# A whole decoder layer: order of one TensorE product, queues of the first loads, place of VectorE work and of the first weight loads

**Profile.** How to read it: one execution, slowest core, us unless ns; L and a number is a source line. 1 busy time by engine, 2 the same in 40 slices (tenths; PEclk the granted TensorE clock), 3 DMA queues, 4 the chain that set the end, 5 groups by cost and what they waited for, 6 DMA issues and landing times.

```text
span 1667.8 us, 23533 instructions
## 1 busy us (share of the span) xinstructions
PE 1518.8 (91%) x6698; PEld 664.3 (40%) x6698; DVE 1032.3 (62%) x2007; ACT 883.1 (53%) x1157; POOL 481.0 (29%) x856
## 2 busy tenths in 40 slices
PE   3889999899999998869898999999998799999999
PEld 2323323233323332323242433334333366666666
DVE  5687887788888778677675776777675110121210
ACT  1477777677777877615555565565665300222221
POOL 5132433333342424254434362543611000000000
PEclk9899999999999999978999999999999999999999
DMA  4340303030303140333233333423330577000000
GB/s 160 88 108 22 92 31 83 31 83 30 82 30 83 34 107 23 87 99 109 66 110 90 102 93 105 114 78 107 85 84 8 128 202 176 0 25 13 25 13 26
DMA packets 99959, 126.45 MB, mean 76 GB/s; under 512 B 10262, under 2 KB 86486, under 8 KB 98582
## 3 DMA queue, kind: packets, MB, share of 16 engines
q1 hardware_dynamic: 96028, 117.50, 25.6%
q10 hardware_dynamic: 3840, 7.87, 1.9%
HBM read 90.41 MB, written 34.91 MB: 75 GB/s over the span
## 4 chain that ended last, share of the span: by engine, by line
PE 69%; DVE 15%; issue 8%; ACT 6%; DMA 1%; POOL 1%; SPq 1%; DVEq 0%; ACTq 0%; POOLq 0%
PE psum L628 9%; PE psum L771 7%; PE psum L958 7%; PE psum L949 7%; PE psum L745 6%; PE psum L757 4%; DVE SS L1455 4%; PE psum L735 4%; PE psum L896 3%; PE psum L722 3%; PE psum L903 3%; PE psum L599 3%; DVE mx L1585 3%; PE psum L641 3%; PE psum L618 3%
## 5 line engine op out<-in xcount | busy, mean ns | idle before, releaser
L1455 DVE SCALAR_TENSOR_TENSOR SS<-psum,cs,G 128x512 f32<-128x512 f32 x512 | 356.7, 743 | 133.6 <-ACT G L990 108.2
L1585 DVE TENSOR_REDUCE mx<-psum 128x1 f32<-128x512 f32 x480 | 313.1, 688 | 143.0 <-PE psum L745 139.3
L1080 ACT ACTIVATE PP<-psum 128x1024 f32<-128x1024 f32 x256 | 257.6, 1023 | 179.3 <-PE psum L757 168.5
L996 ACT ACTIVATE PP<-SS 128x1024 f32<-128x1024 f32 x256 | 269.2, 1052 | 61.7 <-DVE SS L1455 61.4
L628 PE MATMUL psum<-PP,v 128*64 128x512 f32 x1024 | 281.4, 628 | 13.3 <-ACT PP L996 13.3
L990 ACT ACTIVATE G<-psum,cs 128x512 f32<-128x512 f32 x256 | 175.4, 685 | 103.8 <-PE psum L618 100.9
L745 PE MATMUL psum<-heads 96*128 96x512 bf16 x480 | 173.6, 392 | 15.2 <-DVE mx L1585 11.5
L757 PE MATMUL psum<-heads 99*128 99x512 bf16 x508 | 156.5, 391 | 17.9 <-issue 17.7
L771 PE MATMUL psum<-PP,vx 128*32 128x512 f32 x1024 | 140.7, 622 | 4.7 <-ACT PP L1080 4.7
L1155 ACT ACTIVATE heads<-psum 128x512 f32<-128x512 f32 x64 | 38.2, 597 | 160.5 <-PE psum L949 160.5
L1526 DVE TENSOR_TENSOR xs<-psum,xs 128x512 f32 (+1 forms) x16 | 11.1, 692 | 180.0 <-PE psum L958 180.0
(11 more groups left out here) (208 smaller groups left out, 1973.8 us busy)
## 6 DMA issues: line engine op xcount, KB each, us to landing
scr_xk<-part SPq DMA_DIRECT2D x96, 128.0 KB
heads<-scr_xk SPq DMA_DIRECT2D x32, 384.0 KB, 4.2
heads<-scr_q SPq DMA_DIRECT2D x64, 128.0 KB, 4.2
heads<-scr_k SPq DMA_DIRECT2D x64, 128.0 KB, 4.5
v<-in_mask SPq DMA_DIRECT2D x8, 1024.0 KB, 5.0
sq<-scr_n SPq DMA_DIRECT2D x28, 256.0 KB
scr_k<-part SPq DMA_DIRECT2D x48, 128.0 KB
scr_xq<-part SPq DMA_DIRECT2D x48, 128.0 KB
```

What stands on the lines that cost most here:

```text
L996: nc.scalar.activation(PP[:, kb // 2, 2 * (kb % 2):2 * (kb % 2) + 2], SS[:, kb % 2], ACT.Exp).then_inc(exp_done, 1)
L1080: nc.scalar.activation(PP[:, kb % 2, 2 * p:2 * p + 2], psum[:, 2 * p:2 * p + 2], ACT.Exp, scale=float(XD) ** -0.5).then_inc(xexp_done, 1)
L1455: vec.scalar_tensor_tensor(SS[:, kb % 2, half], PAIR[kb % 2][half][:], cs[:, half, h:h + 1], G[:, kb % 2], ALU.mult, (ALU.add, ALU.subtrac ...
L1585: vec.tensor_reduce(mx[:, i % NB, 4 * g + i // NB:4 * g + i // NB + 1], MAXB[i % 2], AX.X, ALU.max, negate=True).then_inc(m_done, 1)
```

**Old kernel.**

| | before |
|---|---|
| time, median of 3 | 1667.46 us (1667.34 to 1674.51) |
| the profiled execution: time | 1669.61 us |
| the profiled execution: span | 1667.8 us |
| TensorE matmul busy | 1518.8 us (91%) |
| VectorE busy | 1032.3 us (62%) |
| ScalarE busy | 883.1 us (53%) |
| GpSimd busy | 481.0 us (29%) |
| mean granted TensorE clock | 0.964 |

**Computes.**

```python
# self-attention: 8 heads, two score sets of 16 columns each
L1 = einsum('bhnd,bhmd->bhnm', l2norm(q1), l2norm(k1)) * cos_scale
L2 = einsum('bhnd,bhmd->bhnm', l2norm(q2), l2norm(k2)) * cos_scale
G = tanh(delta_gain * (L1 - L2))
A1, A2 = softmax(L1 + G), softmax(L2 - G)
y = einsum('bhnm,bhmd->bhnd', A1 - lambda_full * A2, v)
y = y * rsqrt(mean(y * y, -1) + 1e-5) * subln_weight * 0.5
x = x + y @ Wo.T + bo                      # input is layernorm(x)
# cross-attention: 16 heads of 16 columns
x = x + softmax(Q K^T / 4, masked) V @ w_o.T
# feed-forward: top 32 of 64 primitives of rank 64
vals, idx = top_k(logits, 32); w = softmax(vals)
W1 = einsum('k,kir,kro->io', w, A1[idx], B1[idx])   # 256 x 1024
W2 = einsum('k,kir,kro->io', w, A2[idx], B2[idx])   # 1024 x 256
x = x + gelu(layernorm(x) @ W1) @ W2
```

**Change tried.** It has four parts.

1. In self-attention TensorE issues the difference product of the next tile ahead of the slot's job, and no longer behind it.
2. The transfers that place the first four heads of batch 0 are shared: SyncE issues those of `q`, ScalarE those of `k`.
3. VectorE's lumps are spread: the squares and their sums leave the end of `finish_head` for tiles 5 and 6, the statistics of a batch ahead are made in tiles 9 and 10 (two row blocks each) and no longer all in tile 7, and the normalisation goes from tile 16 to 17.
4. The first four pairs of primitives are loaded during the last batch of cross-attention, between its shifts, three of them weighed in units 10 to 12; and all four first-matrix products stand between the five jobs left of cross-attention, where two stood before.

```diff
@@ sync: transfers
+        def first_heads(engine, kind):
+            h = slice(0, 4)
+            scr, j0 = (scr_q, 0) if kind == "q" else (scr_k, 1)
+            engine.wait_ge(parts_ready, 3)
+            for j, i in ((0, 0), (1, 1)) if kind == "q" else ((0, 0), (1, 1), (2, 0)):
+                engine.dma_start(scr[h, :, j].rearrange("h two d s -> (h two) d s"),
+                                 part16[:, i, 2 * j0, :]).then_inc(scr_written[0], 16)
+            engine.wait_ge(scr_written[0], 80)
+            for half in range(2):
+                for i in range(2):
+                    p0 = 64 * half + 32 * i
+                    rows = scr[h, half] if kind == "q" else scr[h, half, i:i + 2]
+                    engine.dma_start(heads[p0:p0 + 32, j0, h], rows.rearrange("h j d s -> (j d) h s")
+                                     ).then_inc(heads_ready[0], 16)
...
             def spread_first_heads():
-                for c in range(KC):
-                    sp.wait_ge(parts_ready, 1 + 2 * c + 2)
-                    write_heads(c)
-                    sp.wait_ge(scr_written[c], 80)
-                    place_heads(0, c)
+                first_heads(sp, "q")
+                sp.wait_ge(parts_ready, 5)
+                write_heads(1)
+                sp.wait_ge(scr_written[1], 80)
+                place_heads(0, 1)
...
+            def load_pairs(i0, i1):
+                for i in range(i0, i1):
+                    for two in range(2):
+                        load_primitive(sp, i, i, two)
...
+                if not one:
+                    sp.wait_ge(picked, 2)
+                    sp.wait_ge(mnext_ready, B)
+                    for c in range(KC):
+                        sp.wait_ge(xparts_ready[c], 2 * B)
+                        sp.wait_ge(xscr_written[c], 144 * B)
+                    load_pairs(0, 2)
                 shift_rows(b, 2, jobs.of["mxT", 1])
+                if not one:
+                    load_pairs(2, 3)
...
                 else:
-                    sp.wait_ge(picked, 2)
...
-                    for i in range(DEEP):
-                        for two in range(2):
-                            load_primitive(sp, i, i, two)
+                    load_pairs(3, DEEP)
@@ tensor, self_sequence
-                    if t in jobs.slot:
-                        job = jobs.slot[t]
-                        self_job(job, jobs, *job_sequence(job, b, par))
-                    if others and t in others:
-                        cross_job(*CROSS_AHEAD[others[t]], others[t])
...
                         difference(T + TILES, 1 - par, 0)
+                    if t in jobs.slot:
+                        job = jobs.slot[t]
+                        self_job(job, jobs, *job_sequence(job, b, par))
+                    if others and t in others:
+                        cross_job(*CROSS_AHEAD[others[t]], others[t])
@@ tensor, behind the last batch
-            pe.wait_ge(weighted, 2)
+            pe.wait_ge(weighted, 2 * DEEP)
+            cross_behind(0)
             compose_first(0, True, False)
-            cross_behind(0)
-            pe.wait_ge(weighted, 4)
-            compose_first(1, False, False)
-            for n in range(1, len(CROSS_BEHIND)):
-                cross_behind(n)
+            cross_behind(1)
+            compose_first(1, False, False, range(1))
+            cross_behind(2)
+            compose_first(1, False, False, range(1, KC))
+            cross_behind(3)
+            compose_first(2, False, False)
+            cross_behind(4)
+            compose_first(3, False, False)
             pe.wait_ge(m_done, FREE + 64 * B)
             pe.wait_ge(xjob_read, cross_last().used + len(CROSS_BEHIND) + 1)
-            for i in range(2):
+            for i in range(DEEP):
                 compose_second(i, i == 0, False).then_inc(composed, 1)
-            for i in range(2, DEEP):
-                compose(i, i)
@@ scalar, ahead of the first tile
-            for job in second.each({"xT", "q", "k"}):
-                if job[0] == "xT":
-                    evacuate_job(job, 1)
-                else:
-                    square(job)
+            for job in second.each({"xT"}):
+                evacuate_job(job, 1)
+            first_heads(act, "k")
+            for job in second.each({"q", "k"}):
+                square(job)
@@ vector, self_sequence
-                    if two and t == 7:
-                        statistics(b + 2)
-                    if two and t == 16:
+                    if before and t == 5:
+                        square_heads(1 - par)
+                    if before and t == 6:
+                        sum_squares()
+                    if two and t in (9, 10):
+                        statistics(b + 2, (2 * t - 18, 2 * t - 17))
+                    if two and t == 17:
                         normalise(b + 2)
@@ vector, cross_sequence and behind it
+                    if not one and t in WEIGHED:      # {10: 0, 11: 1, 12: 2}
+                        i = WEIGHED[t]
+                        dve.wait_ge(pair_loaded[i], 128)
+                        weigh(i, i)
...
-            for i in range(2):
-                dve.wait_ge(pair_loaded[i], 128)
-                weigh(i, i)
+            dve.wait_ge(pair_loaded[DEEP - 1], 128)
+            weigh(DEEP - 1, DEEP - 1)
             for n, (kind, i) in enumerate(CROSS_BEHIND):
                 finish_cross(kind, i, B - 1, cross_last().used + n)
             dve.wait_ge(xjob_read, cross_last().used + len(CROSS_BEHIND) + 1)
-            for i in range(2, DEEP):
-                dve.wait_ge(pair_loaded[i], 128)
-                weigh(i, i)
```

More of the change, by code:

```diff
@@ L99 @@
 AHEAD_SLOTS = {0: 0, 2: 1, 6: 2, 8: 3, 12: 4, 15: 5, 17: 6, 18: 7, 20: 8, 28: 9}
+WEIGHED = {10: 0, 11: 1, 12: 2}
 CROSS_BEHIND = (("group", 3), ("yT", 0), ("yT", 1), ("o", 0), ("o", 1))
@@ L892, in _, with compose_first @@
             cross_sequence(B - 1, cross_last(), False)
-            def compose_first(i, first, final):
+            def compose_first(i, first, final, rows=range(KC)):
                 for n in range(2):
-                    for m in range(KC):
+                    for m in rows:
                         last = nc.tensor.matmul(bank[2 * m + n][:], pa1[i][:, m * P:(m + 1) * P],
@@ L1429, in layer_norm, with statistics @@
                                       ).then_inc(done, 1)
-            def statistics(n):
+            def statistics(n, tiles=range(NB)):
                 xb = xs[:, bass.ds(n, 1)].rearrange("p o t d -> p (o t) d")
-                for t in range(NB):
+                for t in tiles:
                     last = vec.bn_stats(st6[:, t], xb[:, t])
                 link(last)
-                for t in range(NB):
+                for t in tiles:
                     last = vec.bn_aggr(mv[:, t], st6[:, t])
-                last.then_inc(stats_ready, 1)
+                if NB - 1 in tiles:
+                    last.then_inc(stats_ready, 1)
+                else:
+                    link(last)
             def normalise(n):
@@ L1477, in evacuate_job, with finish_head @@
                     vec.tensor_tensor(xb, JOB[k], xb, ALU.add).then_inc(job_read[k], 1)
-            def finish_head(h, o, read, count, par, values_placed=False):
+            def finish_head(h, o, read, count, par):
                 T = o.rearrange("p (t c) -> p t c", t=NB)
@@ L1490, in finish_head, with square_heads, sum_squares @@
                     link(ins)
[L1491 to L1495, removed]
+            def square_heads(par):
+                link(vec.tensor_tensor(ysq[:], Y2[:, par], Y2[:, par], ALU.mult))
+            def sum_squares():
+                vec.tensor_reduce(ssq[:], ysq[:].rearrange("p t (h d) -> p t h d", h=H), AX.X, ALU.add
+                                  ).then_inc(ssq_ready, 1)
             def self_sequence(b, par, jobs, before, more, two, others=None):
@@ L1607, in finish_cross, with weigh @@
                     vec.tensor_tensor(xb, XJOB, xb, ALU.add).then_inc(xjob_read, 1)
+            def weigh(j, i):
+                vec.tensor_scalar(pa1[i], pa1[i], pw[:, 0, bass.ds(j, 1)], None, ALU.mult).then_inc(weighted, 1)
+                vec.tensor_scalar(pb2[i], pb2[i], pw[:, 1, bass.ds(j, 1)], None, ALU.mult).then_inc(weighted, 1)
             def cross_sequence(b, jobs, one, two):
@@ L1733, in _ @@
             dve.wait_ge(job_ps[k], n)
-            finish_head(i, JOB[k], job_read[k], n, 1, True)
+            finish_head(i, JOB[k], job_read[k], n, 1)
+            dve.wait_ge(vx_ready, XG)
+            square_heads(1)
+            sum_squares()
             for i in range(4, 16):
@@ L1764, in _ @@
             cross_sequence(B - 1, cross_last(), False, False)
-            def weigh(j, i):
-                vec.tensor_scalar(pa1[i], pa1[i], pw[:, 0, bass.ds(j, 1)], None, ALU.mult).then_inc(weighted, 1)
-                vec.tensor_scalar(pb2[i], pb2[i], pw[:, 1, bass.ds(j, 1)], None, ALU.mult).then_inc(weighted, 1)
-            for i in range(2):
```

(4 more changed lines are left out.)

**Predicted.** TensorE was taken to bound the kernel, busy 91% of the span, so only idle time could be won. 3.5 + 10 + 3 = 16.5 us, 14.5 kept: 1667.5 - 14.5 = 1653 us, range 1637 to 1665 us.

**Outcome.** Change in run time: -1.2%.

| | before | after |
|---|---|---|
| time, median | 1667.60 us | 1648.96 us |
| ratio, with 95% interval | | 0.9876 (0.985 to 0.9902) |
| span of the profiled execution | 1667.8 us | 1647.2 us |
| mean granted TensorE clock | 0.964 | 0.970 |

The kernel is 18.6 us, or 1.2%, faster. The spans of the two traces differ by 20.6 us, and the starts of single products say where. Self-attention runs from the first difference product to the first value product of cross-attention.

What follows compares the result with a forecast made beforehand.

Steps and rivals of the forecast that it cites:

- 3.5 us at the start: Before the first difference product: splitting the first heads' reads over two queues wins 3.5 us of TensorE's 5.21 us wait.
- 10 us in self-attention: Self-attention: the earlier difference product and spread VectorE lumps win a quarter of 39.7 us of waits, 10 us.
- 3 us net behind cross-attention: Passage behind cross-attention: earlier loads and two further products between leftover jobs fill waits, 3 us net of a shift's delay.
- 2 us of the sum held back: Whole kernel: 14.5 of 16.5 us kept, since batches may wait elsewhere instead.
- the splitting of the issues over two queues shortens the wait: At the start: issues go side by side, the idle ScalarE taking some, for 3.5 us of the 5.21 us wait.
- the earlier difference product gives the chain of tanh, sum and exp a start: Self-attention tiles with a job: tanh, sum and exp start earlier by the job's length; part of the 10 us.
- smaller lumps of VectorE delay fewer sums: Self-attention: spreading VectorE's lumps delays fewer sums; part of the 10 us, with no size of its own.
- a quarter of 39.7 us: Self-attention: share taken of the three products' waits, 44.9 us less 5.2 counted at the start; 10 us.
- That loss: Self-attention, every fourth tile: the difference product must still wait for tanh, now without a job to fill the wait.
- the gain and the delay that the forecast named: Behind cross-attention: small waits such as 0.88 us are filled, while loads may delay a shift a little; 3 us net.
- the strongest slower case: SyncE's 16 loads delay last-batch shift rows several us; tanh waits grow about 1 us per batch; about 1677 us.

**Why the prediction was right in its sum and wrong in some of its terms.**

The forecast was 1653 us, with a range of 1637 to 1665 us; the kernel takes 1648.96 us. Its three terms were 3.5 us at the start (the reads of the first heads on two queues), 10 us in self-attention (the order on TensorE and VectorE's smaller lumps) and 3 us net behind cross-attention (the earlier loads of primitives), with 2 us of the sum held back. Measured in the traces they were 0.2, 16.2 and 3.1 us. Two of the misses go opposite ways, 3.3 us too much and 6.2 us too little, so that the sum came within 4 us is in part luck.

**The main cause of the gain** is VectorE's part of the change, in self-attention: with that part alone the kernel took 1652.06 us against 1671.83 us, a ratio of 0.9872 (0.9853 to 0.9892), and the whole change has 0.9876. Batch 1 of self-attention, which had no time at the lower clock either way, fell from 80.4 to 77.6 us by it. Within it, moving the statistics from tile 7 to tiles 9 and 10 of VectorE's program, and the normalisation to tile 17, gave a ratio of 0.9925 alone, moving the squares and sums 0.9999 alone, and both together more than their sum. The 3.1 us of the last part are too small to show between those two ratios.

**The start: 3.5 us forecast, 0.2 us measured.** The step that failed is that the splitting of the issues over two queues shortens the wait. The issues did end 3.7 us sooner, and TensorE started no sooner. The queues and TensorE's first difference product after (SPq and ACTq issue the reads):

```profile
54.01 1.78 SPq L350 DMA_DIRECT2D heads<-scr_q  x4
...
54.01 1.84 ACTq L350 DMA_DIRECT2D heads<-scr_k  x4
...
62.24 0.59 PE L643 MATMUL psum<-heads 128*128 128x512 f16 x1 [4.93 <-DMA heads<-scr_k]
```

Before, the first read was issued at 54.04 us, the last at 59.09 us, and TensorE started at 62.46 us, 8.4 us behind the first; now it is 8.2 us. Eight reads of 128 KB take that long, whether one queue issues them or two: the last landed at 62.22 us before and at 62.00 us after. A kernel that also held the second half's writes back until the reads had landed took 8.4 us too, so those writes are not what the reads wait for. Why the same data cost the engines more time when it was sent at once (a share of 1.10 and 1.13 in two stretches of 2 us, against 0.16 and 0.85 before) stays open. The Trainium skill, page "DMA: Bandwidth & Descriptors", section "Issuing engines are not separate DMA queues", states that DMAs of several issuing engines run on the same 16 engines, so that only the time of the issue is saved; the trace agrees, and here that time was hidden under the transfer.

**Self-attention: 10 us forecast, 16.2 us measured.** Two things were asked of it, that the earlier difference product gives the chain of tanh, sum and exp a start, and that smaller lumps of VectorE delay fewer sums. The size was taken as a quarter of 39.7 us, the waits of a tile's three products on the page before without the wait at the start. The step that failed is this size: it came out 6.2 us too small, and the waits were the wrong measure: in those rows they fell by only 2 us (39.7 to 37.8 us), since the product that now stands in front collects them. The order on TensorE does help alone (1662.03 us, ratio 0.9935), but taken out of the whole change it costs nothing (ratio 0.986 against 0.9876): its gain overlaps with VectorE's. In tiles 6, 14 and 22 the tile takes 0.87, 0.33 and 0.56 us more with it, where TensorE waits for tanh with a job at hand. That loss was named in the forecast.

What the forecast did not see is that the place of an instruction, and not only its length, sets what it costs. In the kernel before an add of 128x128 elements, 0.29 us long as a rule, took 1.80 us in TensorE's tile 10 of batch 2, from 246.01 to 247.81 us, beside GpSimd's multiply from 245.76 to 247.67 us. It did so, at 1.3 to 1.9 us, in each of batches 1 to 5, which makes 7.3 us on VectorE. In the kernel after it met the multiply in none of them. Other adds of this line were stretched beside other GpSimd instructions: all 40 of them in batches 1 to 5 lost 11.1 us before and 0.5 us after. With the squares and sums moved alone the add met the multiply in batches 1 to 4 and took 1.94 or 1.95 us; in batch 5 it started 0.06 us ahead of the multiply and took 0.29 us. With the statistics moved alone, tiles 10 and 11 of batch 1 lost 2.0 us, and in batch 0, where the multiply doesn't run, 0.5 us. So an estimate is that three quarters of that gain come from the meeting that was avoided and one quarter from the smaller lump; over the whole 16.2 us the two are not separated.

**The clock.** In batches 1 to 6 of self-attention TensorE was granted 1.2 GHz instead of 2.4 GHz for 13.7 us before and for 3.4 us after; it was at most 3.4 us in every kernel with the statistics moved, and 17.1 and 30.7 us in those with the order or the squares changed alone. So the lower clock came along with the statistics in VectorE's tile 7; as a cause of its own it is not separated from them. It explains the smaller part: before, batch 2 had 6.8 us at 1.2 GHz, within its tiles 10 to 12, and tiles 11 and 12 took 2.4 us more than in batch 1, which had none. As other tiles were shorter, the batch took 81.5 us against 80.4 us. At 2.4 us for 6.8 us, the 10.3 us less at the lower clock are worth an estimate of 3.6 us of the 16.2 us, and batch 1, without any in either kernel, fell by 3.0 us. The Trainium skill, page "TensorE: Matmul & The Clock Gate", section "Terms", gives the penalty as the throttled time times the share of pulses withheld, an estimate of 3.4 us for that batch. The measured 2.4 us in its tiles, and 1.0 us over the batch, decide.

**Behind cross-attention: 3 us net forecast, 3.1 us measured.** It is 3.9 us won behind the last value product and 0.8 us lost in the last batch, the gain and the delay that the forecast named. The stretch behind took 359.3 to 359.9 us in the five kernels with the loads and products in their old place and 354.4 to 355.4 us in the three with them moved. The passage after:

```profile
1295.03 1.09 PE L750 MATMUL psum<-cst,acc 128*128 128x128 f32 x4 [2.67 <-issue]
1295.91 5.54 PE L921 MATMUL psum<-v,SS 128*128 128x512 f32 x8
1301.28 0.60 PE L743 MATMUL psum<-cst,Y 128*128 128x128 f32 x4
1301.72 1.88 PE L921 MATMUL psum<-v,SS 128*128 128x512 f32 x4
1303.44 0.60 PE L743 MATMUL psum<-cst,Y 128*128 128x128 f32 x4
...
1305.59 1.89 PE L760 MATMUL psum<-wx,yT 128*128 128x256 f32 x8
1307.32 3.60 PE L921 MATMUL psum<-v,SS 128*128 128x512 f32 x8
...
1315.91 7.07 PE L928 MATMUL psum<-sq,raw 128*128 128x256 f32 x32
```

Behind the first wait no row has idle time ahead of it. Before, four had it, between the leftover jobs and ahead of the second matrix:

```profile
1322.99 0.66 PE L718 MATMUL psum<-cst,Y 128*128 128x128 f32 x4 [0.69 <-ACT yT L1102]
1324.34 1.99 PE L735 MATMUL psum<-wx,yT 128*128 128x256 f32 x8 [0.69 <-ACT yT L1102]
1327.11 1.99 PE L735 MATMUL psum<-wx,yT 128*128 128x256 f32 x8 [0.78 <-DVE xs L1607]
1329.98 7.14 PE L903 MATMUL psum<-sq,raw 128*128 128x256 f32 x32 [0.88 <-DVE xs L1607]
```

They make 3.0 us. The loss is the delay of a shift by the loads, here from SyncE's queue and TensorE:

```profile
1262.37 0.47 SPq L327 DMA_DIRECT2D sq<-in_b  x1
1262.94 1.30 SPq L469 DMA_DIRECT2D scr_mx<-mxT  x1
1265.96 0.23 SPq L471 DMA_DIRECT2D heads<-scr_mx  x1
```

```profile
1267.64 0.60 PE L782 MATMUL psum<-heads 99*128 99x512 bf16 x2 [0.81 <-DMA heads<-scr_mx]
```

The first 16 transfers of primitives (two pairs) end right ahead of the shift, and TensorE waits 0.81 us for it, not the several us of the strongest slower case. This wait was 0.81, 1.39 and 1.33 us in the three kernels with the loads there, and stood in none of the five others.

**Holding 2 us back.** The forecast kept 14.5 of 16.5 us, in case the batches wait elsewhere. The sum came out larger, so nothing had to be held back; the 3.3 us missing at the start were more than made up in self-attention. The first seven batches of cross-attention, 1.0 us shorter in the traces, had no term: they took 504.2 to 507.0 us over all the kernels, and their difference is put down to no part of the change.

**What to carry to other kernels.**

Ask of work that is moved not only how long it is, but what runs on GpSimd at its new place: here the move of 1.8 us of statistics by two or three tiles freed a small add that had been stretched sixfold. Changes that mend the same stall don't add up: measure each alone and each taken out of the whole. And before an issue is shared between two queues, look at the share of the DMA engines behind it: where the transfers go on after the last issue, as here for 2.7 us, a second queue may bring nothing.

**What the runs showed of the hardware that was not expected.**

- A VectorE add of two SBUF inputs, 0.29 us as a rule, took up to 1.95 us beside a GpSimd multiply of 128x1024 elements, and ended 0.14 us behind it. All 15 such adds of the kernel before that took over 0.5 us ended 0.14 or 0.15 us behind a two-input instruction of GpSimd; statistics of VectorE (two blocks, 0.74 us) beside the same multiply were not stretched.
- VectorE's normalisation still meets GpSimd in the kernel after. Four of its instructions took 3.81 us there in batch 2, and 1.37 us undisturbed in the same batch before. In batches 1 to 5 it loses 2.4 us each, of which the tile periods show little: tile 19 took 2.3 us, against 2.1 us in batch 6, which has no normalisation.
- Moving the first four heads' reads to two queues raised the DMA share from 0.16 to 1.08 between 56 and 58 us, and brought their user forward by 0.2 us only.
